# Plain float32 products for the scores and the weighted sums of a gated cross attention

## The diff under test

The scores are one float32 product for each batch and half of q: raw q (copied out of PSUM, half by ScalarE and half by VectorE) with the raw memory. The sums a are one float32 product of the raw memory with the raw, transposed weights of the softmax. Their parts and the sums of halves go away; the softmax reads the scores in PSUM, and a is split into high and low straight out of PSUM. The memory has one buffer in each layout, and its next load waits for the product that reads it. In the opening there are 8 warm-up products in place of 9, the scores of the first group stand ahead of the last fold, the gate products of its first two batches are no longer interleaved, and VectorE rounds the first x where it had rounded the first weights. In the tail the small sum with epsilon goes from VectorE to ScalarE.

```diff
-WARM_UP = 9
+WARM_UP = 8
...
-            def split_q(g):
-                for k in range(EC):
-                    act.wait_ge(q_made, EC * g + k + 1)
-                    hi(q_hi[:, k], ps_q[k][:, :]).then_inc(q_hi_done, 1)
+            def keep_q(g):
+                act.wait_ge(q_made, EC * g + 1)
+                act.copy(q[:, 0], ps_q[0][:, :].rearrange("p (b s) -> p b s", b=GB)).then_inc(q0_done, 1)
...
-                    last = act.activation(exps[:, b, :], scores[:, b, :], ACT.Exp,
+                    last = act.activation(exps[:, b, :], ps_s[b // 2][:, b % 2 * M:(b % 2 + 1) * M], ACT.Exp,
...
-                    act.wait_ge(a_sum_done, GB * g + b + 1)
-                    hi(a_hi[:, b], a_sum[:, b]).then_inc(a_hi_done, 1)
+                    act.wait_ge(a_made, GB * g + b + 1)
+                    hi(a_hi[:, b], a_of(b)).then_inc(a_hi_done, 1)
...
+            act.wait_ge(sq_done, B)
+            act.wait_ge(constants, 3)
+            act.activation(half_eps[:, :], half_sq[:, :], ACT.Identity, bias=eps[:, :]).then_inc(half_eps_done, 1)
...
             dve.wait_ge(ld_head[0], 16)
-            dve.tensor_copy(w_hi[:, 0, :], w_raw[:, 0, :]).then_inc(w0_hi_done, 1)
+            dve.tensor_copy(xt_hi[:, 0, 0], xt0_raw[:, 0]).then_inc(xt0_hi_done, 1)
...
                 if first:
-                    pe.wait_ge(a_sum_done, 1)
+                    pe.wait_ge(a_lo_done, 1)
                 else:
                     pe.wait_ge(xt_lo_done, GB * g)
-                    pe.wait_ge(a_sum_done, GB * g - 2)
+                    pe.wait_ge(a_lo_done, GB * g - 2)
...
             def stage_scores(g, first=False):
 
-                pe.wait_ge(q_lo_done, EC * (g + 1))
-                if first:
-                    pe.wait_ge(mt0_lo_done, 1)
-                else:
-                    pe.wait_ge(mt_lo_done, g)
-                    pe.wait_ge(a_sum_done, GB * g)
+                pe.wait_ge(q0_done, g + 1)
+                pe.wait_ge(q1_done, g + 1)
+                pe.wait_ge(ld_mt, 16 * (g + 1))
+                if not first:
+                    pe.wait_ge(a_lo_done, GB * g)
                 for b in range(GB):
-                    at_col = b % 2 * 2 * M
                     for k in range(EC):
-                        last = side_by_side(ps_s[b // 2][:, at_col:at_col + 2 * M], (q_hi[:, k, b], q_lo[:, k, b]),
-                                            mt[:, b, k], k == 0, k == EC - 1)
+                        last = pe.matmul(ps_s[b // 2][:, b % 2 * M:(b % 2 + 1) * M], q[:, k, b], mt[:, b, k],
+                                         start=k == 0, stop=k == EC - 1)
...
-            def stage_a(g):
-
-                pe.wait_ge(at_lo_done, g + 1)
+            def stage_a(g, first=False):
+
+                pe.wait_ge(ld_m, 16 * (g + 1))
+                if first:
+                    pe.wait_ge(first_at_done, 1)
+                else:
+                    pe.wait_ge(ld_swapped, QB * 16 * g)
                 for b in range(GB):
                     for k in range(EC):
-                        last = side_by_side(ps_a[b][:, k * 2 * S:(k + 1) * 2 * S],
-                                            (m_hi[:, b, chunk(k)], m_lo[:, b, chunk(k)]), at[:, b], True, True)
+                        last = pe.matmul(ps_a[b][:, k * S:(k + 1) * S], m[:, b, chunk(k)],
+                                         at[:, b] if first else swapped[:, :, b, :], start=True, stop=True)
...
             fold(2)
+            stage_scores(0, first=True)
             fold(3)
-            stage_scores(0, first=True)
-            gate_x(0, 0, 0, range(2), free=False)
-            gate_x(0, 0, 1, range(2), free=False)
-            gate_x(0, 0, 0, range(2, 3), free=False)
+            gate_x(0, 0, 0, free=False)
             pe.wait_ge(constants, 3)
             first_transpose()
-            gate_x(0, 0, 1, range(2, 3), free=False)
-            gate_x(0, 0, 0, range(3, DC), free=False)
-            gate_x(0, 0, 1, range(3, DC), free=False)
-            pe.wait_ge(m0_lo_done, 1)
-            stage_a(0)
+            gate_x(0, 0, 1, free=False)
+            stage_a(0, first=True)
```

More of the change, by code:

```diff
@@ L62, in gated_cross_attention @@
         xt_hi, xt_lo = sb("xt_hi", [P, 2, DC, GB, S], F32R), sb("xt_lo", [P, 2, DC, GB, S], F32R)
[L63 to L66, removed]
+        mt = sb("mt", [P, GB, EC, M])
+        m = sb("m", [P, GB, E])
+        q = sb("q", [P, EC, GB, S])
+        spare = sb("spare", [P, 2, QB, GB, Q])
+        at = sb("at", [P, GB, S])
         a_hi, a_lo = sb("a_hi", [P, GB, EC, S], F32R), sb("a_lo", [P, GB, EC, S], F32R)
@@ L75, in gated_cross_attention @@
         x_rows = sb("x_rows", [P, 2, GB, D])
-        mt_raw = sb("mt_raw", [P, GB, EC, M])
-        m_raw = sb("m_raw", [P, GB, E])
-        scores = sb("scores", [P, GB, M])
         row_max = sb("row_max", [P, GB])
@@ L84, in gated_cross_attention @@
         attn = sb("attn", [P, GB, M])
-        spare = sb("spare", [P, 2, QB, GB, Q])
         blocks, swapped = spare[:, 0], spare[:, 1]
         wt_raw = spare[:, :, :, :, :].rearrange("p a i b n -> p a (i b n)")
-        a_sum = sb("a_sum", [P, GB, EC, S])
         row = sb("row", [P, 2, D])
@@ L125, in gated_cross_attention @@
         w_hi_done, w_lo_done = sem("w_hi_done"), sem("w_lo_done")
-        w0_hi_done = sem("w0_hi_done")
+        xt0_hi_done = sem("xt0_hi_done")
         wc_hi_done, wc_lo_done = sem("wc_hi_done"), sem("wc_lo_done")
@@ L132, in gated_cross_attention @@
         xt1_hi_done, xt1_lo_done = sem("xt1_hi_done"), sem("xt1_lo_done")
[L133 to L137, removed]
+        q0_done, q1_done = sem("q0_done"), sem("q1_done")
+        first_at_done = sem("first_at_done")
         a_hi_done, a_lo_done = sem("a_hi_done"), sem("a_lo_done")
-        s_sum_done, a_sum_done = sem("s_sum_done"), sem("a_sum_done")
         wa_made = sem("wa_made")
@@ L155, in gated_cross_attention, with a_of @@
         zeroed, constants = sem("zeroed"), sem("constants")
+        def a_of(b):
+            return ps_a[b][:, 0:EC * S].rearrange("p (k s) -> p k s", k=EC)
         block = ctx.enter_context(nc.Block())
@@ L175, in load_mt @@
             def load_mt(g):
-                sp.dma_start(mt_raw[:, :, :, :], mem_t[g]).then_inc(ld_mt, 16)
+                sp.dma_start(mt[:, :, :, :], mem_t[g]).then_inc(ld_mt, 16)
             def load_m(g):
-                sp.dma_start(m_raw[:, :, :], mem[g]).then_inc(ld_m, 16)
+                sp.dma_start(m[:, :, :], mem[g]).then_inc(ld_m, 16)
             def store(g, b):
@@ L193, in slots @@
             def slots(g, p, first=False, left=NG):
+                if left > 1:
+                    sp.wait_ge(a_made, GB * (g + 1))
+                    load_m(g + 1)
                 if not first:
@@ L206, in slots @@
                     load_xt(g + 3, 1 - p)
-                if left > 2:
-                    sp.wait_ge(mt_lo_done, g + 1)
-                    load_mt(g + 2)
                 if first:
@@ L215, in slots @@
                 if left > 2:
-                    sp.wait_ge(m_lo_done, g + 1)
-                    load_m(g + 2)
+                    sp.wait_ge(s_made, 2 * (g + 2))
+                    load_mt(g + 2)
                 store(g, 1)
@@ L233, in _ @@
             sp.dma_start(wt_raw[:, :, :], w_mem_t).then_inc(ld_wt, 16)
-            sp.wait_ge(mt0_lo_done, 1)
-            load_mt(1)
             sp.dma_start(bias[:, :], b_gate.partition_broadcast(P)).then_inc(ld_bias, 16)
@@ L239, in _ @@
             sp.dma_start(gain[:, :], norm_w.partition_broadcast(P)).then_inc(ld_gain, 16)
-            sp.wait_ge(m0_lo_done, 1)
-            load_m(1)
+            sp.wait_ge(s_made, 2)
+            load_mt(1)
             load_xt(2, 0)
@@ L323, in softmax, with keep_first_at @@
                 last.then_inc(exp_done, 1)
-            def split_first_at():
+            def keep_first_at():
                 act.wait_ge(t_made, 1)
[L327 to L332, removed]
+                act.copy(at[:, :, :], ps_t[:, :].rearrange("p (b s) -> p b s", b=GB)).then_inc(first_at_done, 1)
             def split_a(g):
                 for b in range(GB):
-                    act.wait_ge(a_sum_done, GB * g + b + 1)
-                    hi(a_hi[:, b], a_sum[:, b]).then_inc(a_hi_done, 1)
+                    act.wait_ge(a_made, GB * g + b + 1)
+                    hi(a_hi[:, b], a_of(b)).then_inc(a_hi_done, 1)
             def square(g, b):
@@ L357, in slots @@
                 if not last:
-                    split_mt(g + 1)
-                if not last:
-                    split_q(g + 1)
+                    keep_q(g + 1)
                 tanh(g, 0)
@@ L372, in slots @@
                 square(g, 1)
-                if not last:
-                    split_m(g + 1)
                 tanh(g, 2)
@@ L380, in slots @@
                 if not last:
-                    split_at(g + 1)
                     tanh(g, 3)
@@ L394, in split_head @@
                 act.wait_ge(ld_head[c], 16)
```

(140 more changed lines are left out.)

10 lines of the change are left out of this document (removed).

## What the kernel has to compute

```python
memory_proj = einsum('bme,de->bmd', memory, W_mem)
scores = einsum('bnd,bmd->bnm', x, memory_proj) / sqrt(512)
attn = softmax(scores, axis=-1)
memory_context = einsum('bnm,bmd->bnd', attn, memory_proj)
gate = sigmoid(einsum('bnf,df->bnd', concatenate([x, memory_context]), W_gate) + b_gate)
fused = x + gate * memory_context
out = fused * rsqrt(mean(fused ** 2) + 1e-6) * norm_w
```

## Baseline

| | |
|---|---|
| time, median of 3 runs | 269.15 us (268.85 to 269.19) |
| the profiled execution | 269.0 us, its span 267.1 us |
| TensorE busy | 260.4 us, 97% of the span |
| TensorE weight loads (overlap the products) | 218.8 us |
| VectorE busy | 210.8 us, 79% |
| ScalarE busy | 124.0 us, 46% |
| GpSimd busy | 31.2 us, 12% |
| granted TensorE clock, mean | 0.998 of full speed |

### Its profile

One profiled execution on the slowest core, in us unless ns is written; L12 is line 12 of the kernel. 1 busy time (PEld: TensorE's weight loads), 2 busy tenths in 40 slices (PEclk: granted clock), 3 DMA queues, 4 the chain that ended last, 5 costly groups with the idle time before them and its releaser, 6 DMA issues.

```text
span 267.1 us, 3832 instructions
## 1 busy us (share of the span) xinstructions
PE 260.4 (97%) x1277; PEld 218.8 (82%) x1277; DVE 210.8 (79%) x359; ACT 124.0 (46%) x281; POOL 31.2 (12%) x71
## 2 busy tenths in 40 slices
PE   8999999999999999999999999999999999999991
PEld 4888888888888888888888888888888888888891
DVE  3788999898878786896968968887868978677564
ACT  3885654453463454452454534534545424343322
POOL 1000002210021111210112100201112101111120
PEclk9999999999999999999999999999999999999999
DMA  6998932407731293306623184402533051112112
GB/s 206 410 419 322 415 115 74 167 0 269 283 118 40 98 371 125 118 2 226 286 79 118 39 342 168 131 26 110 204 118 118 2 236 56 63 42 79 39 40 80
DMA packets 15998, 41.08 MB, mean 154 GB/s; under 512 B 1776, under 2 KB 5616, under 8 KB 14064
## 3 DMA queue, kind: packets, MB, share of 16 engines
q1 hardware_dynamic: 15840, 40.77, 40.2%
q10 hardware_dynamic: 144, 0.13, 0.1%
HBM read 30.67 MB, written 10.22 MB: 153 GB/s over the span
## 4 chain that ended last, share of the span: by engine, by line
PE 93%; DVE 2%; issue 2%; ACT 1%; POOL 0%; POOLq 0%; DVEq 0%
PE ps_gate L752 15%; PE ps_gate L753 15%; PE ps_gate L754 15%; PE ps_ctx L752 6%; PE ps_ctx L754 6%; PE ps_ctx L753 6%; PE ps L758 6%; PE ps L759 6%; PE ps L752 5%; PE ps L754 5%; PE ps L753 5%; PE ps_gate L910 1%; PE ps L792 1%; PE ps L789 1%; PE ps L795 1%
## 5 line engine op out<-in xcount | busy, mean ns | idle before, releaser
L752 PE MATMUL ps_gate<-wx_hi,xt_hi 128*128 128x512 f32 (+1 forms) x128 | 49.7, 388 | 0.0
L753 PE MATMUL ps_gate<-wx_lo,xt_hi 128*128 128x512 f32 (+1 forms) x128 | 49.5, 387 | 0.0
L754 PE MATMUL ps_gate<-wx_hi,xt_lo 128*128 128x512 f32 (+1 forms) x128 | 49.4, 386 | 0.0
L348 ACT ACTIVATE row<-row 128x512 f32<-128x512 f32 x31 | 19.6, 631 | 49.4 <-DVE row L565 49.4
L273 POOL TENSOR_TENSOR safe_sq<-mean_sq,eps 128x1 f32<-128x1 f32 x31 | 9.9, 320 | 225.2 <-ACT squares L342 225.2
L342 ACT ACTIVATE squares<-row 128x512 bf16<-128x512 f32 x31 | 19.5, 630 | 32.8 <-DVE row L579 32.8
L572 DVE SCALAR_TENSOR_TENSOR row<-row,ps_ctx 128x512 f32<-128x512 f32 x31 | 21.2, 685 | 15.6 <-ACT row L348 15.4
L565 DVE TENSOR_TENSOR row<-ps_gate,bias 128x512 f32<-128x512 f32 x31 | 21.2, 683 | 12.8 <-PE ps_gate L754 12.1
L754 PEld LDWEIGHTS ps_gate<-wx_hi,xt_lo 128*128 128x128 f32 x128 | 24.0, 188 | 5.0
L752 PEld LDWEIGHTS ps_gate<-wx_hi,xt_hi 128*128 128x128 f32 x128 | 24.1, 188 | 4.5
L753 PEld LDWEIGHTS ps_gate<-wx_lo,xt_hi 128*128 128x128 f32 x128 | 24.1, 188 | 4.3
(11 more groups left out here) (113 smaller groups left out, 529.0 us busy)
## 6 DMA issues: line engine op xcount, KB each, us to landing
x_rows<-x_dram SPq DMA_DIRECT2D x8, 1024.0 KB, 5.0
out_dram<-result SPq DMA_DIRECT2D x31, 256.0 KB, 2.0
xt_raw<-x_t_dram SPq DMA_DIRECT2D x7, 1024.0 KB, 7.1
mt_raw<-mem_t_dram SPq DMA_DIRECT2D x8, 512.0 KB, 7.7
m_raw<-mem_dram SPq DMA_DIRECT2D x8, 512.0 KB, 3.3
blocks_dram<-spare SPq DMA_DIRECT2D x7, 256.0 KB, 2.0
spare<-blocks_dram SPq DMA_DIRECT2D x28, 64.0 KB, 1.9
x_rows<-head_dram SPq DMA_DIRECT2D x4, 384.0 KB, 5.6
```

The lines of the kernel that those rows point to most:

```text
L348: act.activation(row[:, b % 2], row[:, b % 2], ACT.Tanh, scale=0.5).then_inc(tanh_done, 1)
L752: pe.matmul(dst, left[0], right[0], start=first, stop=False)
L753: pe.matmul(dst, left[0], right[1], start=False, stop=False)
L754: return pe.matmul(dst, left[1], right[0], start=False, stop=end)
```

## Measured

Change in run time: -1.1%.

The changed kernel takes 265.89 us (median of 4 runs, 265.71 to 266.03) and the kernel before, run beside it, 269.0 us (268.78 to 269.19). The ratio is 0.9888, with a 95% interval of 0.9876 to 0.9900: about 3.0 us less (3.1 us by the medians, 3.2 us between the two traces).

What follows compares the result with a forecast made beforehand. The prediction took TensorE to bound the kernel and summed 269.15 - 1.7 (products) - 0.2 (opening) - 0.1 (tail) to about 267.2 us. It forecast 267.3 us, range 265.5 to 269.9.

Steps and rivals of the forecast that it cites:

- TensorE bounds the kernel: Whole kernel: TensorE is busy 260.4 us, 97% of the span, and no new wait was seen.
- The price of a plain product: Scores and weighted sums: four times 128 columns with one fixed part make 0.227 us, 13 ns less than now.
- the term of 1.7 us: Scores and weighted sums: the gain of 13 ns for each plain product, over 128 products.
- The rival: Plain products expose the transposes' extra 0.045 us twice, 0.30 us each; kernel near 277 us; slower was given 0.18.
- What is removed from VectorE and ScalarE is off that path: About 22 us of sums of halves and as many splits go, off TensorE's path unless a new wait forms.
- The start: Opening: saves at most 0.43 us of one warm-up product, likelier 0.2 us, as the first real product awaits rounded operands.
- The tail: End of the kernel: taking one small step off VectorE saves 0.1 us.

## Review

### Why the prediction was right about the products and wrong about the waits

The main cause of the 3.0 us gained is the price of the products. The scores and weighted sums took 256 float32r products of 256 columns, and now take 128 plain float32 products of 128 columns. With 256 float32r products of that size in their place (of tiles that were rounded already, so that the real scores and sums are left out) and everything else of the change kept, the kernel took 268.03 us instead of 265.89 us: about 2.1 us, two thirds of the gain, and a group of four batches went back from 30.84 to 31.08 us. Most of the rest are two waits of TensorE for VectorE early in the kernel, 0.75 us in the trace before, which are gone.

**TensorE bounds the kernel: right.** 55.7 us of VectorE work and 26.6 us of ScalarE work disappeared, and in a steady group only 0.24 us was gained, which is what its two product stages give (1.91 us each before, 1.785 us after). No new wait formed: by the starts, no product behind the first 7 us waits in the changed kernel. The work removed from VectorE had been put at about 44 us; it was more, since the sums of halves alone took 32.8 us (21.8 us for a, 11.0 us for the scores), but in a steady group that bought nothing.

**The price of a plain product, estimated at 0.227 us from four times its 128 columns and one fixed part of 13 ns: right in kind, the term of 1.7 us too small.** With every plain product made twice the kernel took 28.5 us more, 0.2225 us for each. Four times 128 columns at 0.418 ns, the step per column of the float32r products, are 0.214 us, so the fixed part is some 9 ns. The pair of float32r products it replaces costs 1.91 us / 8 = 0.239 us, so 128 x 0.0165 us = 2.1 us were gained where 1.7 us had been forecast. The four times are inferred from this price at one width. The Trainium skill says in FP8 and Floating Point Precision, TensorE Precision Notes, that true FP32 takes "4 passes through PE array", one for each pairing of high and low parts. By that rule the four times 128 columns follow, and the measured 0.2225 us agrees.

**The rival, plain products at 0.30 us because float32 weights cost more, near 277 us: did not happen.** It was drawn from four float32 transposes that start 0.098 us apart, more than their 128 columns need. In the traces a plain product is two instructions 0.106 us apart, and twice 128 columns at 0.418 ns are 0.107 us, so nothing beyond that shows in either. A transpose is no longer than one such instruction.

**"What is removed from VectorE and ScalarE is off that path": the step that failed.** It looked for new waits, not for old ones, and took all that VectorE loses to be worth nothing. The kernel before had two, both for VectorE and both in the first 51 us: the transposes of the first softmax weights started 0.41 us late (21.62 to 22.26 us where the step is 0.227 us) and the second group's weighted sums 0.34 us late (50.29 to 50.78 us, and 0.08 us more at the product behind). The profile printed 0.25 us of idle time for the first and none for the second, because the modelled ends of the products ahead overlap the gap. Both are gone: 0.75 us that the forecast lacked. For the first the runs show how. With two kinds of VectorE's removed steps (the one that fills the softmax's tile and the one on the transposed weights) and TensorE's old order of the opening both put back, the transposes waited 0.65 us and the kernel took 266.74 us (266.1 to 266.9). With the steps but the new order it took 266.02 us (265.38 to 266.25), with the old order but without the steps 265.83 us, and in neither did they wait. So the shorter softmax and the new order each remove that wait, and together they don't add up. For the second it was not the step on the transposed weights: put back so in the new order, without the splits of the memory, it ended 1.4 us before its product. VectorE's whole queue had been too full, 13.41 us busy of the 14 us in question against 10.79 us after; this is read from the traces, and which of the removed steps did it stays open.

**The start, forecast at 0.2 us: open.** Between the trace before and the one after it is 0.34 us, but in six kernels with the new start the same product of the opening starts anywhere from 7.83 to 8.30 us (8.35 us before). With nine warm-up products and the old division of the first rounding put back the kernel took 266.08 us against 265.89 us of the changed one, in ranges that overlap a little (265.97 to 266.13, and 265.71 to 266.03).

**The tail, forecast at 0.1 us: wrong, nothing.** From the last product's start to the VectorE step that needs the small sum there were 1.58 us before and 1.59 us after. On ScalarE the sum starts 0.13 us sooner, but it takes 0.29 us instead of 0.15 us, and the VectorE step still waits for it.

The forecast of 267.3 us was 1.4 us too high, and the measured time lies 0.4 us above the lower end of its range. Its terms add up to 2.0 us of gain, and the two traces differ by 3.2 us: 0.4 us more from the price, 0.75 us from the two waits, 0.14 us more at the start, and 0.1 us less in the tail. The 267.3 us also stood 0.15 us above the sum of their own terms.

### What to carry to other kernels

A split product whose two parts stream side by side as two instructions costs two fixed parts for each block (0.239 us here for two of 256 columns). For a block 128 columns wide one plain float32 product was cheaper here (0.2225 us), and it takes the splitting and the adding of halves with it. Other widths were not measured. Before judging the load of a second engine to be free, take the differences between the starts of the bound engine's instructions over the whole kernel, the opening included: waits shorter than the modelled overlap are printed as no idle time. Two changes that remove the same wait must be costed together.

### What the runs showed of the hardware

- A plain float32 product of 128 x 128 by 128 columns costs 0.2225 us in a row of them, and the trace shows it as two instructions 0.106 us apart; what is missing to the price, some 0.08 us for a whole stage whether of 8 or of 16 products, shows as a late second start in the float32r products that follow. Read the price from two lengths of the stage, not from one. Four float32 transposes of 128 columns start 0.088 to 0.098 us apart and are followed by the same late start.
- In the first microseconds the starts of products lie twice as far apart: the warm-up products 0.43 us, where 512 columns otherwise step at 0.23 us, the ratio of 1.2 GHz to 2.4 GHz, while the granted clock reads 1.00 from 0.7 us on. TensorE had worked since 0.78 us in all traces, with printed pauses of 0.55 us at most. Where the short step came early, the first six products and the wait behind them took 2.0 to 2.1 us; in the kernel before they took 2.64 us. What sets the moment is open.
